# Attention over edge tiles: order of the two first pairs, weights read from PSUM, and another form for the sum matrix

**Profiler page.** The page is one execution under the profiler, slowest core; times in us unless marked ns, Lnnn a source line. Parts: engine busy times, 40 slices in busy tenths (PEclk is TensorE's granted clock), DMA queues, the critical chain, the costliest instruction groups (busy, mean ns, idle before and its releaser), DMA issues. The chain is left out here.

```text
span 3672.8 us, 36239 instructions
## 1 busy us (share of the span) xinstructions
PE 1901.4 (52%) x10027; PEld 1450.0 (39%) x10027; DVE 1666.4 (45%) x3631; ACT 800.7 (22%) x2302; POOL 2052.4 (56%) x2054
## 2 busy tenths in 40 slices
PE   3460004900003630000359999478888787259995
PEld 3230003400002310000259999445555453249995
DVE  4334444343335543333840000468888886442123
ACT  2113431100000200000213333224444443111110
POOL 2777775777776777776402222057777774313331
PEclk9555556555556655555659999779999998569997
DMA  4666665576664476666131223357667664224434
GB/s 116 200 211 204 203 202 173 182 230 208 203 203 161 145 249 205 210 203 202 38 133 48 70 94 105 87 174 217 204 206 210 208 193 151 79 101 156 129 98 131
DMA packets 260177, 600.51 MB, mean 164 GB/s; under 512 B 54528, under 2 KB 147037, under 8 KB 259663
## 3 DMA queue, kind: packets, MB, share of 16 engines
q0 software_dynamic: 94688, 260.18, 24.7%
q1 hardware_dynamic: 140348, 313.51, 23.7%
q10 hardware_dynamic: 25011, 25.36, 2.9%
HBM read 341.66 MB, written 258.21 MB: 163 GB/s over the span
## 5 line engine op out<-in xcount | busy, mean ns | idle before, releaser
L1297 POOL DMA_INDIRECT sb_layer_state<-dram_table,sb_src_at x1176 | 1149.6, 978 | 438.7 <-issue 438.1
L1335 DVE SCALAR_TENSOR_TENSOR sb_layer_state<-sb_layer_state,sb_keep_neg 128x256 f32<-128x256 f32 x1173 | 570.3, 486 | 918.4 <-DMA sb_layer_state<-dram_table,sb_src_at 841.7
L1688 POOL DMA_INDIRECT sb_att_at_src<-dram_head_table,sb_tile_src x416 | 488.7, 1175 | 256.4 <-issue 200.0
L2369 PEld LDWEIGHTS ps_L_ffn_h<-sb_new,sb_L_ffn_w_in 128*128 128x128 f32 x3840 | 451.8, 194 | 9.7 <-issue 1.9
L2369 PE MATMUL ps_L_ffn_h<-sb_new,sb_L_ffn_w_in 128*128 128x128 f32 x3840 | 453.0, 277 | 2.4 <-ACT sb_new L2413 2.4
L1434 PE MATMUL ps_layer_y<-sb_ident,sb_layer_state 128*128 128x128 f32 x6 | 2.1, 446 | 837.6 <-DVE sb_layer_state L1335 837.6
L2519 POOL DMA_INDIRECT dram_L_ffn_rows_out<-sb_new,sb_L_ffn_place x120 | 118.1, 984 | 493.5 <-DVE sb_new L2466 282.3
L1434 PEld LDWEIGHTS ps_layer_y<-sb_ident,sb_layer_state 128*128 128x128 f32 x6 | 0.9, 205 | 838.6 <-DVE sb_layer_state L1335 838.6
L2381 PE MATMUL ps_L_ffn_o<-sb_L_ffn_w_out,sb_new 128*128 128x256 f32 x1408 | 323.4, 379 | 0.0
L2381 PEld LDWEIGHTS ps_L_ffn_o<-sb_L_ffn_w_out,sb_new 128*128 128x128 f32 x1408 | 258.3, 190 | 30.3
L1736 PE MATMUL ps_att_h<-sb_att_rows,sb_att_spread 128*128 x832 | 262.3, 441 | 0.2 <-DVE sb_att_prod L1895 0.2
(11 more groups left out here) (393 smaller groups left out, 3006.2 us busy)
## 6 DMA issues: line engine op xcount, KB each, us to landing
dram_states<-sb_layer_state SPq DMA_DIRECT2D x165, 896.0 KB, 4.4
dram_head_states<-sb_cur SPq DMA_DIRECT2D x52, 1088.0 KB, 5.5
sb_L_ffn_w_in<-in_L_ffn_w_dram SPq DMA_DIRECT2D x38, 512.0 KB
sb_layer_state<-dram_table,sb_src_at POOLq DMA_INDIRECT x1176, 3.1
sb_att_nodes<-dram_tile_nodes SPq DMA_DIRECT2D x52, 256.0 KB, 6.7
sb_L_ffn_w_in<-in_L_ffn_W_dram SPq DMA_DIRECT2D x11, 1024.0 KB
sb_L_ffn_w_out<-in_L_ffn_W_dram SPq DMA_DIRECT2D x11, 1024.0 KB
sb_L_ffn_w_out<-in_L_ffn_w_dram SPq DMA_DIRECT2D x19, 512.0 KB
```

The costliest lines, as they stand in the source:

```text
L1297: pool.indirect_dma_start(out=state[:, c % U, :], out_offset=None, in_=table, in_offset=bass.IndirectOffsetOnAxis(ap=g.src_at[:, c:c + 1], ...
L1335: dve.scalar_tensor_tensor(out=state[:, c % U, :], in0=state[:, (c - 1) % U, :], scalar=g.keep_neg[:, c:c + 1], in1=state[:, c % U, :], op ...
L1688: pool.indirect_dma_start(out=at_src[:, t % SLOTS, :], out_offset=None, in_=table, in_offset=bass.IndirectOffsetOnAxis(ap=g.tile_src[:, t: ...
L2369: last = pe.matmul(ps_h[:, s, (j * HC + c) * P:(j * HC + c + 1) * P], w_in[:, k, j, half, c * P:(c + 1) * P], row_t[:, s, half * P:(half + ...
```

**Timings so far.**

| | us |
|---|---|
| median of three runs | 3681.65 |
| lowest and highest | 3675.99, 3690.79 |
| the profiled execution's own time | 3674.62 |
| its span in the profile | 3672.8 |
| TensorE busy (52%) | 1901.4 |
| VectorE busy (45%) | 1666.4 |
| ScalarE busy (22%) | 800.7 |
| GpSimd busy (56%) | 2052.4 |

**Computes.**

```python
h = (x @ W.T).reshape(n, H, D)                    # n = 3125, H = 8 heads, D = 32
h_src, h_dst = h[src], h[dst]
alpha = einsum('ehd,hd->eh', h_src, a_src) + einsum('ehd,hd->eh', h_dst, a_dst)
enc = relu(edge_attr @ edge_W.T + edge_b).reshape(-1, H, D)
alpha = alpha + sum(enc * h_dst, axis=-1)
alpha = where(alpha >= 0, alpha, 0.2 * alpha)
amax = segment_max(alpha, dst)
ex = exp(alpha - amax[dst])
denom = segment_sum(ex, dst)
attn = ex / maximum(denom[dst], 1e-10)
out = segment_sum(h_src * attn[..., None], dst).reshape(n, H * D) + bias
```

**Change tried.** On TensorE the first two pairs of a step are made before the scores of the batch before are transposed, and the exponentials and maxima are turned back at the end of the step, not after its third pair. ScalarE's order follows. `weigh` reads the weights from `ps_b`, where TensorE has turned them, and no longer from ScalarE's copy (which is still made, for the sums); it waits for both of the batch's copies, and the turning back of a batch waits until the batch before is weighed. `build_hot` compares in a scalar-tensor-tensor instruction that adds 0.0 to the ramp first, with the two operands exchanged.

```diff
@@ -1644,6 +1644,7 @@
         ps_h = g.ps(name + "_h", [P, 4, 512], ctx=ctx)
         ps_sum = g.ps(name + "_sum", [P, 2, 512], ctx=ctx)
         ps_b = g.ps(name + "_b", [P, 512], ctx=ctx)
+        back = ps_b[:, P:2 * P].rearrange("p (a t h) -> p a t h", a=2, t=B)
         with nc.Block() as block:
             @block.sync
             def _(sp):
@@ -1749,8 +1750,11 @@
 
                     pe.wait_ge(raised, i + 1)
                     pe.wait_ge(tops_cut, i + 1)
+                    if i >= 1:
+                        pe.wait_ge(weighed, QUADS * i)
                     for a in range(2):
-                        end = pe.transpose(ps_b[:, P + B * H * a:P + B * H * (a + 1)], back64[:, a, :], g.ident[0:B * H, 0:B * H])
+                        at = P + B * H * a
+                        end = pe.transpose(ps_b[:, at:at + B * H], back64[:, a, :], g.ident[0:B * H, 0:B * H])
                     end.then_inc(back_turned, 1)
 
                 def sums(k, half):
@@ -1770,15 +1774,24 @@
                         _, blocks = nc.values_load_multi_w_load_instructions(
                             g.tile_block[0:1, B * s:B * (s + 1)], engines=[mybir.EngineType.PE], min_val=0, max_val=NB - 1,
                             skip_runtime_bounds_check_because="a count of 24 comparisons")
-                    for j in range(PAIRS):
-                        if s < BATCHES:
-                            front(PAIRS * s + j, blocks)
-                        if j == 0 and 1 <= s <= BATCHES:
-                            turn_scores(s - 1)
-                        if j == 2 and 1 <= s <= BATCHES:
-                            turn_back(s - 1)
-                        if s >= 3:
-                            sums(QUADS * (s - 3) + j // 2, j % 2)
+                    if s < BATCHES:
+                        front(PAIRS * s, blocks)
+                        front(PAIRS * s + 1, blocks)
+                    if 1 <= s <= BATCHES:
+                        turn_scores(s - 1)
+                    if s >= 3:
+                        sums(QUADS * (s - 3), 0)
+                        sums(QUADS * (s - 3), 1)
+                    if s < BATCHES:
+                        front(PAIRS * s + 2, blocks)
+                    if s >= 3:
+                        sums(QUADS * (s - 3) + 1, 0)
+                    if s < BATCHES:
+                        front(PAIRS * s + 3, blocks)
+                    if s >= 3:
+                        sums(QUADS * (s - 3) + 1, 1)
+                    if 1 <= s <= BATCHES:
+                        turn_back(s - 1)
 
                 pe.wait_ge(ends_got.sem, ends_got.at(64))
                 pe.wait_ge(parts_in, QUADS * BATCHES)
@@ -1832,9 +1845,8 @@
                     for k in range(QUADS * i, QUADS * (i + 1)):
                         if k >= PARTS:
                             act.wait_ge(summed, 4 * (k - PARTS + 1))
-                        both = ps_b[:, P:2 * P].rearrange("p (a t h) -> p a t h", a=2, t=B)
                         act.copy(part[:, k % PARTS, :, D:W].rearrange("p t (a h) -> p a t h", a=2),
-                                 both[:, :, 4 * (k % 2):4 * (k % 2) + 4, :]).then_inc(parts_in, 1)
+                                 back[:, :, 4 * (k % 2):4 * (k % 2) + 4, :]).then_inc(parts_in, 1)
 
                 def evict(k, half):
 
@@ -1846,15 +1858,25 @@
                         act.copy(state[:, i % 2, t % B, :], ps_sum[:, t % 2, 0:W]).then_inc(evicted, 1)
 
                 for s in range(BATCHES + 3):
-                    for j in range(PAIRS):
-                        if s < BATCHES:
-                            positive(PAIRS * s + j)
-                        if j == 1 and 1 <= s <= BATCHES:
-                            raise_scores(s - 1)
-                        if j == 3 and 1 <= s <= BATCHES:
-                            send_parts(s - 1)
-                        if s >= 3:
-                            evict(QUADS * (s - 3) + j // 2, j % 2)
+                    if s < BATCHES:
+                        positive(PAIRS * s)
+                        positive(PAIRS * s + 1)
+                    if s >= 3:
+                        evict(QUADS * (s - 3), 0)
+                    if 1 <= s <= BATCHES:
+                        raise_scores(s - 1)
+                    if s >= 3:
+                        evict(QUADS * (s - 3), 1)
+                    if s < BATCHES:
+                        positive(PAIRS * s + 2)
+                    if s >= 3:
+                        evict(QUADS * (s - 3) + 1, 0)
+                    if s < BATCHES:
+                        positive(PAIRS * s + 3)
+                    if s >= 3:
+                        evict(QUADS * (s - 3) + 1, 1)
+                    if 1 <= s <= BATCHES:
+                        send_parts(s - 1)
 
                 act.wait_ge(ends_turned, 1)
                 for k in range(2):
@@ -1942,18 +1964,21 @@
 
                 def weigh(k):
 
-                    dve.wait_ge(parts_in, k + 1)
+                    dve.wait_ge(parts_in, QUADS * (k // QUADS + 1))
                     p = part[:, k % PARTS, :, :]
                     dve.tensor_tensor(p[:, :, 0:D].rearrange("p t (h l) -> p t h l", h=H),
                                       by_head(at_src[:, slots(4 * k, 4), 0:A])[:, :, :, 0:HD],
-                                      p[:, :, D:A].unsqueeze(3).broadcast_to([P, 4, H, HD]), ALU.mult).then_inc(weighed, 1)
+                                      back[:, 0, 4 * (k % 2):4 * (k % 2) + 4, :].unsqueeze(3)
+                                      .broadcast_to([P, 4, H, HD]), ALU.mult).then_inc(weighed, 1)
 
                 def build_hot(k):
 
                     if k >= 4:
                         dve.wait_ge(summed, 4 * (k - 3))
-                    dve.tensor_tensor(hot[:, k % 4, :, :], g.tile_node[:, 4 * k:4 * k + 4].unsqueeze(2).broadcast_to([P, 4, P]),
-                                      g.ramp[:].unsqueeze(1).broadcast_to([P, 4, P]), ALU.is_equal).then_inc(hot_built, 1)
+                    dve.scalar_tensor_tensor(out=hot[:, k % 4, :, :], in0=g.ramp[:].unsqueeze(1).broadcast_to([P, 4, P]),
+                                             scalar=0.0,
+                                             in1=g.tile_node[:, 4 * k:4 * k + 4].unsqueeze(2).broadcast_to([P, 4, P]),
+                                             op0=ALU.add, op1=ALU.is_equal).then_inc(hot_built, 1)
 
                 build_spread(0)
                 for s in range(BATCHES + 2):
```

**Effect.** Change in run time: +1.2%.

| | before | after |
|---|---|---|
| median | 3678.82 us (four runs) | 3726.89 us (four runs) |
| ratio after/before, 95% interval | | 1.0121 (1.0100 to 1.0142) |
| profiled span | 3672.8 us | 3722.4 us |
| attention stage, start of the first relu to start of the last eviction | 667 us | 720 us |
| TensorE busy | 1901.4 us | 1926.4 us |

A forecast was written before the change was run, and what follows sets the result against it. The prediction took a TensorE-VectorE ring of waits to bound the attention stage at 12.5 us a batch. About 11.4 us was expected: 52 x 1.1 us = 57 us, 3682 - 57 = 3625 us, range 3598 to 3662 us.

The forecast's parts named there:

- The step that failed: Attention stage: second pair ahead of the transpose gives TensorE over 1.5 us of work; batch falls from 12.5 to about 11.4 us.
- both waits: Attention stage: TensorE's for the scores, 1.55 us a batch, and VectorE's for the second pair, 1.1 us; both should mostly go.
- The wait for the scores: TensorE waits at the transpose until VectorE finishes the scores, 37.3 us in 300, 1.55 us a batch; should mostly go.
- VectorE's wait for the pairs: VectorE waits for the second pair of products, 26.2 us in 300, 1.1 us a batch; should mostly go.
- its new wait for the turned scores: VectorE meets a new, smaller wait, since the turned scores come a pair later; no size given.
- if GpSimd gained nothing: Case in which the gathers do not shorten: 52 x 0.8 us gained, giving 3640 us.
- the next limit: GpSimd in the attention stage: gathers 225.5 us and issue gaps 53.6 us, 11.6 us a batch, with 0.9 us waiting for slots.
- 12.5 us ring of TensorE and VectorE: Attention stage: TensorE waits for VectorE's scores, VectorE for TensorE's second pair; 12.5 us a batch, no engine full.
- the PSUM term: GpSimd's gathers, mean 1175 ns: if two-SBUF-operand VectorE operations stretch them, the rewrites may give some back; part counted on.
- The path to slower that was named: ScalarE evicts second sums behind the exponentials, TensorE stands before third sums; 0.5 us a batch more gives 3708 us; slower 0.05.

**Why the prediction was wrong.**

**The main cause.** TensorE's load of the next step's eight block numbers lies behind the turning back at the end of a step, and the turning back now waits for the weighing. That wait empties TensorE's queue, and the load, hidden before, is exposed. From 2500 to 2800 us it takes about 0.6 us in nine batches, 0.92 in one and 1.4 to 1.9 us in twelve. With a long load TensorE has worked 0.32 us of 2.9, and its granted clock goes to 0.60 for the next 4.3 us, so that the two first pairs take 1.98 and 1.71 us and not 1.16. With nothing changed but that load, put ahead of the turning back, the kernel took 3634.32 us and not 3726.89: 93 us (98 by the ratios to before, 0.9856 and 1.0121), twice the whole loss. All 52 loads then took 0.6 us. No run parts the share of the exposure, of the load's greater length and of the lower clock in this.

**The step that failed.** The prediction said that the second pair fills the time in which TensorE stood for the scores, so both waits go and a batch costs 11.4 us. The wait for the scores did go (from 1.55 us a batch to none). But the forecast priced only waits that the change takes away. It left out the one that the diff adds, and what stands in program order behind it. VectorE's second weighing is late in its step, and the turning back was put at the end of TensorE's, so the new wait met an empty queue: about 1.0 us for the weighing, 1.0 us for the load, and two pairs at the lower clock. VectorE's wait for the pairs, which was to go as well, stayed (24.9 us in 300 after 26.2), and its new wait for the turned scores, which was to be smaller, is larger (32.9 us). A small slip lies beside this: if GpSimd gained nothing, its own 11.6 us a batch would give 52 x 0.9 us and 3635 us, not 3640.

**The wait alone.** With the wait kept and the weights still in PSUM but the load ahead of it, the kernel was faster than before by 1.4%, although TensorE stood 1.2 us a batch for the weighing. Moving the turning back one pair into the next step, where the weighing is over and the load already done, brought 3596.15 us (2.5% faster), another 38 us. In that order TensorE stands 14.7 us in 300 for the scores, and VectorE 0.3 us in all for TensorE, so both waits are mostly gone, as the forecast had it; 3596 is even just below its range of 3598 to 3662.

**What bounded the kernel before.** The prediction held GpSimd, at 11.6 us a batch, to be the next limit below a 12.5 us ring of TensorE and VectorE. It was closer than that. With the new order, weights read from SBUF and no added wait, the kernel took 3685.19 us against 3686.71 before; with the turning back between the pairs and weights from SBUF it took 3688.80 against 3688.84. In both TensorE's stand for the weighing was gone or small (none, and 4.4 us in 300), and nothing was gained: VectorE stood 39 to 42 us in 300 for gathered rows (4.3 before), and TensorE's wait for the scores came back with it (50.2 and 45.4 us, after 37.3). GpSimd's own work and issue gaps are only 11.5 to 11.7 us a batch there, as the forecast reckoned; with its wait for slots, 31 to 35 us in 300, the engine has no time left. A mean hides what makes rows late. The timeline of the kernel before (start us, length) shows it:

```profile
2695.21 2.87 POOL L1688 DMA_INDIRECT sb_att_at_src<-dram_head_table,sb_tile_src  x1 [0.30 <-issue]
...
2696.04 1.21 DVE L1947 TENSOR_TENSOR sb_new<-sb_att_at_src,sb_new 128x1024 f32<-128x1024 f32 x1
...
2698.38 2.05 POOL L1688 DMA_INDIRECT sb_att_at_src<-dram_head_table,sb_tile_src  x1 [0.30 <-issue]
2698.39 1.21 DVE L1947 TENSOR_TENSOR sb_new<-sb_att_at_src,sb_new 128x1024 f32<-128x1024 f32 x1
```

The gathers end 0.83 us after a weighing has ended, and take 2.9 and 2.0 us; one left alone takes 0.95. From 2500 to 2800 us 30 of the 192 gathers end so (1.5 to 2.9 us) and 24 do 0.82 us after a comparison of the sum matrix (0.98 to 1.60 us). Together they are 41 of the 44 us that the gathers there lose. The wait for slots comes on top, since the same weighing frees them.

**The size of the PSUM term.** The prediction counted on "part of" the gathers' excess. All of it went in the changed kernel: 1175 to 945 ns, 0.23 x 8 = 1.8 us of GpSimd's time a batch. There that was worth nothing, since with the weights in SBUF and the wait kept it took 3723.54 us. Where TensorE no longer stands it was worth 92 us (3688.80 to 3596.15). The two rewrites were not alike. With the weights in PSUM no gather is held up by a weighing any more. The sum matrix's new form changed nothing (3596.68 us with the old form, 3596.15 with the new, gathers 988 and 990 ns), since both its operands still lie in SBUF: in the 3596 us kernel 25 gathers in 300 us still end 0.82 us after such a comparison, and 13 after the building of the spread matrix. In the changed kernel none does, because there the comparison, all but once, starts over 0.26 us into the gather that it meets; that is a matter of the order in which the instructions happen to fall, and not of their form.

The Trainium skill, "SBUF — State Buffer", section "Who interferes with whom", says that a VectorE instruction with two SBUF inputs contends with a GpSimd instruction that reads SBUF, and infers that a tensor-tensor instruction does not hold up the making of descriptors. The first agrees with the rows here, of the weighing and of the comparison (30 and 24 gathers held up in 300 us; with one input of the weighing in PSUM, none by it). The inference does not fit them, if the gather's time on GpSimd is that work, and the measurement decides.

**The path to slower that was named.** The forecast gave 0.05 to slower, by one path: ScalarE evicts behind the exponentials, and TensorE stands for it. TensorE's weight loads do wait for evictions 14.4 us in 300 in the changed kernel, but also 15.6 and 16.4 us in the two fastest orders (3634 and 3596 us), so this was not the cause. The kernel came out slower by a path that the forecast did not have.

**What stays open.** Why the exposed load is at times long. In all eight kernels traced, 416 loads, the 54 that took over 0.9 us are those in whose first 0.6 us at least 51 packets of the store of the states were on their way; at the 362 shorter ones there were at most 13. The load at the end of a step behind the wait falls on that store, one made earlier does not. That is a coincidence without exception, but no run moved the store alone, and the traces do not show by what the two would meet. Reading from PSUM without the wait was not tried: the transposes write to the one tile from which the weighing reads, and there is no second copy.

**What to carry to other kernels.**

Price every wait that a diff adds, and look at what follows it in the same engine's program: the register loads here were free only while the queue ahead of them was full, so put such work ahead of a wait, not behind it. Put a wait on another engine at the place where that engine is surely done, even if this splits a neat order. Look, too, at which transfers run while a sequencer loads. And before a ring of waits is declared the limit, look at the longest instances of the engine that is second, not at its mean: the gain from one repair may show only once the other is made.

**What the runs showed of the hardware.**

- The load of eight registers takes 587 to 642 ns when TensorE has work queued (all 52, in the kernel before and in the one with the load ahead of the turning back). Behind the wait it takes as little in 23 of 52 cases, and 0.90 to 2.28 us in the other 29, each time with the store of the states on its way. The Trainium skill, "DMA: Bandwidth & Descriptors", section "Latency and other measured facts", gives a floor of about 600 ns for such a load; the short ones agree, and nothing there covers the long ones.
- After 2.9 us with 0.32 us of work, TensorE ran the next 4.3 us at a granted clock of 0.60; after stands of 1.3 us (as in the kernel before, 2603.5 to 2604.8 us) the clock in the following 3.7 us was 1.00. Two short stands in a row can thus cost more than twice one. (Now and then a pair took 1.8 to 2.1 us in the kernel before too, 5 of 39 in a row, so one stand is not always free.) The Trainium skill, "TensorE: Matmul & The Clock Gate", section "Part 1: The HAM clock gate", has just these two levels, 1.2 and 2.4 GHz, and lets the clock fall with idleness; the trace agrees.
- Moving one operand of a VectorE multiplication from SBUF to PSUM did not change its own length (1213 and 1210 ns), and shortened the mean of GpSimd's gathers from 1175 to 990 ns in the same order of work.
- The weighing and the comparison, with both operands in SBUF, held up a gather when they ran early in it, and the gather then ended some 0.82 us after the instruction; one that began late in a gather did not. In the kernel before, from 2500 to 2800 us, a weighing ran 0.12 us after the start of 27 gathers and a comparison 0.12 us after that of 24, and all 51 were stretched (to 0.98 us or more); with the weights in PSUM a weighing ran there in 27 gathers of the 3596 us kernel, and all took 0.94 to 0.95 us. In that kernel the gathers run:

```profile
L1689 POOL DMA_INDIRECT sb_att_at_src<-dram_head_table,sb_tile_src x216: 940/946/1432, 2500.1 to 2799.9; - x108
```

and in the kernel before (duration ns min/median/max):

```profile
L1688 POOL DMA_INDIRECT sb_att_at_src<-dram_head_table,sb_tile_src x192: 940/947/2868, 2499.7 to 2798.7; - x192
```
